# Source-ordered edge rows stored lane by lane in chunks of eight tiles, with the place computed on VectorE

### Which function is being tuned?

```python
# layer 1 (H = 256)
env = 0.5 * (cos(d * pi / CUTOFF) + 1.0) * (d < CUTOFF)
rbf = exp(-0.5 * ((d[:, None] - centers) / (abs(widths) + EPS_W)) ** 2)
r = rbf * env[:, None]
r = silu(r @ rbf_w1 + rbf_b1) @ rbf_w2 + rbf_b2
W = silu(r @ filt_w1 + filt_b1)
W = silu(W @ filt_w2 + filt_b2) @ filt_w3 + filt_b3
msg = (x[col] @ node_w + node_b) * W
agg = segment_sum(msg, row, num_segments=x.shape[0])
h = layernorm(x + agg) * ln_g + ln_b
x = layernorm(x + h * sigmoid(h @ gate_w + gate_b))
# layer 2: mean over the edges of w * x, forward for the first 128 columns, backward for the others
x = layernorm(x + concat(x_fwd, x_bwd))
```

### What does the change do?

A row of s_rows gets another place: within a chunk of 8 tiles, the row of lane l and tile j lies at 8 l + j, so that the eight rows that a lane loads are side by side. From the rank (tile number times 128 plus lane) VectorE takes the place with a copy to integers, three shift-and-mask instructions and two ORs. A chunk is then loaded as 8,384 bytes per lane. A blank tile is no longer 16 pieces copied from DRAM, but 128 rows written from SBUF with a stride of 8 rows; SyncE reads two numbers for its address.

```diff
-        s_v = s_rows.rearrange("(t p) f -> p t f", p=P)
+        s_spot = s_rows.rearrange("(l j) f -> l j f", j=PT)
+        s_chunk = s_rows.rearrange("(c l j) f -> l c j f", l=P, j=PT)
...
-            sp.dma_start(blank_s, tpl_s[:, :]).then_inc(blanks_out, 16)
...
+            def spots(lo, n):
+                return [nc.values_load_multi_w_load_instructions(
+                    spot[0:1, k, bass.ds(lo, n)], [mybir.EngineType.SP], min_val=0, max_val=most,
+                    skip_runtime_bounds_check_because="a tile of at most SR, taken apart")[1]
+                    for k, most in ((0, S8 * P - P), (1, PT - 1))]
+
             def blank_ends(lo, hi):
                 for j in range(lo, hi, GT):
-                    for r in fill_numbers(0, j, min(GT, hi - j), ST - 1):
-                        sp.dma_start(s_tiles[bass.ds(r, 1), :, :], s_blank).then_inc(fill_out, 16)
+                    for first_lane, j8 in zip(*spots(j, min(GT, hi - j))):
+                        sp.dma_start(s_spot[bass.ds(first_lane, P), bass.ds(j8, 1), :], tpl_s[:, None, :]
+                                     ).then_inc(fill_out, 16)
...
-                sp.dma_start(s_buf[b], s_v[:, bass.ds(c * PT, PT), :]).then_inc(s_in[b], 16)
+                sp.dma_start(s_buf[b][:, None, :, :], s_chunk[:, bass.ds(c, 1), :, :]).then_inc(s_in[b], 16)
...
-                A(adr[b][:, :], rank8[b % 2][:, :, 0], ACT.Copy).then_inc(rec_staged, 1)
+                A(adr[b][:, :], place[b % 2][:, 0, :], ACT.Copy).then_inc(rec_staged, 1)
...
                 V.tensor_reduce(rank8[b % 2][:, :, :].rearrange("p t f -> p (t f)"),
-                                prod.rearrange("p t (f n) -> p (t f) n", f=2), AX.X, ALU.add).then_inc(rank_done, 1)
+                                prod.rearrange("p t (f n) -> p (t f) n", f=2), AX.X, ALU.add).then_inc(placing, 1)
+                row, lane8, tile8 = (place[b % 2][:, k, :] for k in range(3))
+                dve.wait_ge(placing, 4 * g + 1)
+                V.tensor_copy(row, rank8[b % 2][:, :, 0]).then_inc(placing, 1)
+                dve.wait_ge(placing, 4 * g + 2)
+                V.tensor_scalar(lane8, row, P - 1, 3, ALU.bitwise_and, ALU.logical_shift_left)
+                V.tensor_scalar(tile8, row, 7, PT - 1, ALU.logical_shift_right, ALU.bitwise_and)
+                V.tensor_scalar(row, row, 10, 10, ALU.logical_shift_right, ALU.logical_shift_left).then_inc(placing, 1)
+                dve.wait_ge(placing, 4 * g + 3)
+                V.tensor_tensor(row, row, lane8, ALU.bitwise_or).then_inc(placing, 1)
+                dve.wait_ge(placing, 4 * g + 4)
+                V.tensor_tensor(row, row, tile8, ALU.bitwise_or).then_inc(rank_done, 1)
```

More of the change, by code:

```diff
@@ L20 @@
 SR = ST + NB
+S8 = -(-SR // 8)
 assert ST % 16 == 0 and G0 % 4 == 0
@@ L60, in build @@
     x1_half = nc.dram_tensor("x1_half", (NP, HALF), f32).ap()
-    s_rows = nc.dram_tensor("s_rows", (SR * P, RW), f32).ap()
+    s_rows = nc.dram_tensor("s_rows", (S8 * 8 * P, RW), f32).ap()
     d_rows = nc.dram_tensor("d_rows", ((SR + ST) * P, DW), f32).ap()
@@ L64, in build @@
     de_rows = nc.dram_tensor("de_rows", (2, EC * P), f32).ap()
-    blank_s = nc.dram_tensor("blank_s", (P, RW), f32).ap()
     blank_d = nc.dram_tensor("blank_d", (P, DW), f32).ap()
@@ L113, in build @@
         fill = sb("fill", [P, 2, NB + 3], i32)
+        spot = sb("spot", [P, 2, 2 * NB], i32)
+        place = [sb(f"place{k}", [P, 3, GT], i32) for k in range(2)]
         ends = sb("ends", [P, NB], i32)
@@ L136, in build @@
         rank8 = [sb(f"rank8{k}", [P, GT, 2]) for k in range(2)]
-        AW = 28200
+        AW = 27968
         arena = sb("arena", [P, AW])
@@ L230, in build @@
         tile_no = early(ST)
+        blank_tile = early(2 * NB).bitcast(i32)
         reached = early(ST)[0:NB, :].bitcast(bf16).rearrange("p (f t) -> p f t", f=2)
@@ L268, in build @@
         y_out = [sem(f"y_out{b}") for b in range(2)]
-        bases_set = sem("bases_set")
+        bases_set, placing = sem("bases_set"), sem("placing")
         hot_done, rank_mm, prod_done, rank_done = sem("hot_done"), sem("rank_mm"), sem("prod_done"), sem("rank_done")
@@ L318, in build @@
         xT_v = xT.rearrange("(k p) (c n) -> c p k n", p=P, c=CHUNKS)
-        s_v = s_rows.rearrange("(t p) f -> p t f", p=P)
+        s_spot = s_rows.rearrange("(l j) f -> l j f", j=PT)
+        s_chunk = s_rows.rearrange("(c l j) f -> l c j f", l=P, j=PT)
         d_v = d_rows.rearrange("(t p) f -> p t f", p=P)
-        s_tiles = s_rows.rearrange("(t a p) f -> t a (p f)", a=PIECES, p=P // PIECES)
         d_tiles = d_rows.rearrange("(t a p) f -> t a (p f)", a=PIECES, p=P // PIECES)
-        s_blank = blank_s.rearrange("(a p) f -> a (p f)", a=PIECES)[None, :, :]
         d_blank = blank_d.rearrange("(a p) f -> a (p f)", a=PIECES)[None, :, :]
@@ L409, in _ @@
                 y_step(c)
-            sp.wait_ge(blanks_out, 32)
+            sp.wait_ge(blanks_out, 16)
             def fill_numbers(f, lo, n, most):
@@ L426, in blank_rest @@
                 sp.dma_start(d_tiles[bass.ds(r, 1), :, :], d_blank).then_inc(tail_out, 16)
-                for f, v, tpl in ((0, s_tiles, s_blank), (1, d_tiles, d_blank)):
-                    r = fill_numbers(f, NB, 1, ST)[0]
-                    sp.dma_start(v[bass.ds(r + i, 1), :, :], tpl).then_inc(tail_out, 16)
+                first_lane, j8 = (v[0] for v in spots(i + NB, 1))
+                sp.dma_start(s_spot[bass.ds(first_lane, P), bass.ds(j8, 1), :], tpl_s[:, None, :]
+                             ).then_inc(tail_out, 16)
+                r = fill_numbers(1, NB, 1, ST)[0]
+                sp.dma_start(d_tiles[bass.ds(r + i, 1), :, :], d_blank).then_inc(tail_out, 16)
             def load_de(g, q, b):
@@ L1327, in starts @@
                 step(V.tensor_copy(fill[:, f, NB:NB + 1], start[:, NB - 1:NB]))
+                if f == 0:
+                    V.tensor_scalar(blank_tile[:, 0:NB], start[:, :], -1.0, None, ALU.add)
+                    step(V.tensor_scalar(blank_tile[:, NB:2 * NB], tile_no[:, 0:NB], start[:, NB - 1:NB], None, ALU.add))
+                    V.tensor_scalar(spot[:, 0, :], blank_tile[:, :], 3, 7, ALU.logical_shift_right,
+                                    ALU.logical_shift_left)
+                    V.tensor_scalar(spot[:, 1, :], blank_tile[:, :], PT - 1, None, ALU.bitwise_and)
                 V.tensor_scalar(fill[:, f, 0:NB], start[:, :], -1.0, None, ALU.add).then_inc(fill_set, 1)
```

### What does the profiler show before the change?

One profiled execution on the slowest core, in us unless ns is written; L12 is line 12 of the kernel. 1 busy time (PEld: TensorE's weight loads), 2 busy tenths in 40 slices (PEclk: granted clock), 3 DMA queues, 4 the chain that ended last, 5 costly groups with the idle time before them and its releaser, 6 DMA issues.

```text
span 4630.9 us, 75128 instructions
## 1 busy us (share of the span) xinstructions
PE 3520.2 (76%) x15915; PEld 2558.8 (55%) x15916; DVE 2396.1 (52%) x7014; ACT 1628.9 (35%) x4273; POOL 3397.0 (73%) x3664
## 2 busy tenths in 40 slices
PE   9999999999999999989999544444443555555554
PEld 6665555555555555557887444444442555555554
DVE  7656555655655655642337422222222866666667
ACT  5555555555555455446667211111110000000002
POOL 2777777777777777776774777777777777777776
PEclk9999999999999999999999555555555977777775
DMA  8444444444444444439993111111112534443443
GB/s 270 141 141 140 138 138 139 139 141 140 139 137 141 138 139 141 139 117 298 291 293 112 63 53 53 52 53 53 52 53 72 136 98 107 107 108 99 108 107 112
DMA packets 432904, 590.24 MB, mean 127 GB/s; under 512 B 65408, under 2 KB 349568, under 8 KB 431264
## 3 DMA queue, kind: packets, MB, share of 16 engines
q0 software_dynamic: 128512, 318.04, 22.2%
q1 hardware_dynamic: 304336, 271.57, 20.5%
HBM read 412.14 MB, written 197.28 MB: 132 GB/s over the span
## 4 chain that ended last, share of the span: by engine, by line
POOL 60%; issue 21%; PE 9%; DVE 5%; POOLq 2%; DMA 2%; SPq 1%; DVEq 0%; ACT 0%; ACTq 0%
POOL s_rows L556 16%; POOL d_rows L596 15%; POOL arena L614 15%; POOL arena L548 14%; PE ps L1108 7%; POOLq L327 1%; PE ps L1034 1%; DVE arena L1634 1%; POOLq L328 1%; DMA arena<-s_rows 0%; DVE arena L1418 0%; DVE arena L1623 0%; DVE stats L1520 0%; SPq L421 0%; DMA arena<-x_half,idx 0%
## 5 line engine op out<-in xcount | busy, mean ns | idle before, releaser
L596 POOL DMA_INDIRECT d_rows<-arena,adr x832 | 803.7, 966 | 299.4 <-issue 251.6
L548 POOL DMA_INDIRECT arena<-y_rows,idx x784 | 756.5, 965 | 295.8 <-issue 237.1
L556 POOL DMA_INDIRECT s_rows<-arena,adr x784 | 771.2, 984 | 243.1 <-issue 238.0
L614 POOL DMA_INDIRECT arena<-x_half,idx x800 | 759.6, 949 | 243.8 <-issue 237.7
L1164 PE MATMUL ps<-agg,arena 128*128 x1664 | 415.1, 428 | 489.4 <-ACT arena L813 482.9
L1034 PE MATMUL ps<-f3s,arena 128*128 128x256 f32 x3136 | 729.2, 386 | 31.4 <-ACT ps L693 26.4
L1023 PE MATMUL ps<-arena,f2s 128*128 128x512 f32 x1568 | 705.1, 592 | 0.4 <-ACT arena L665 0.4
L1217 PE MATMUL ps<-arena 128*128 128x128 f32 x1664 | 336.3, 365 | 479.4 <-DMA arena<-x_half,idx 419.3
L1034 PEld LDWEIGHTS ps<-f3s,arena 128*128 128x128 f32 x3136 | 584.1, 190 | 169.4 <-ACT ps L693 86.7
L1430 DVE TENSOR_TENSOR arena<-arena,ps 128x512 f32<-128x512 f32 x392 | 269.8, 688 | 776.8 <-PE ps L1034 764.7
L1164 PEld LDWEIGHTS ps<-agg,arena 128*128 128x128 f32 x1664 | 356.9, 317 | 541.4 <-issue 541.4
(11 more groups left out here) (225 smaller groups left out, 5034.1 us busy)
## 6 DMA issues: line engine op xcount, KB each, us to landing
arena<-s_rows SPq DMA_DIRECT2D x104, 1048.0 KB, 5.6
arena<-d_rows SPq DMA_DIRECT2D x52, 1040.0 KB
arena<-de_rows SPq DMA_DIRECT2D x392, 128.0 KB, 3.7
d_rows<-arena,adr POOLq DMA_INDIRECT x832, 2.3
s_rows<-blank_s SPq DMA_DIRECT2D x98, 131.0 KB
arena<-x_half,idx POOLq DMA_INDIRECT x800
arena<-y_rows,idx POOLq DMA_INDIRECT x784
s_rows<-arena,adr POOLq DMA_INDIRECT x784
```

The costliest lines, as they stand in the source:

```text
L548: pool.indirect_dma_start(gath[b][:, t, :], None, y_rows, bass.IndirectOffsetOnAxis(ap=idx[b][:, t:t + 1], axis=0)).then_inc(gathered[b], 16)
L556: pool.indirect_dma_start(s_rows, bass.IndirectOffsetOnAxis(ap=adr[b][:, t:t + 1], axis=0), msg[b][:, t, :], None).then_inc(scattered[b], 16)
L596: pool.indirect_dma_start(d_rows, bass.IndirectOffsetOnAxis(ap=adr2[b][:, t:t + 1], axis=0), drow[b][:, t, :], None).then_inc(scattered_d[ ...
L614: pool.indirect_dma_start(gath2[b][:, t, :], None, x1_half, bass.IndirectOffsetOnAxis(ap=places[:, at0 + t:at0 + t + 1], axis=0)).then_inc ...
```

### How long did it take before?

| | |
|---|---|
| median of 3 runs | 4634.63 us |
| profiled execution, its span | 4632.73 us, 4630.9 us |
| PE, DVE, ACT, POOL busy in the span | 3520.2, 2396.1, 1628.9, 3397.0 us |
| 1000 to 1900 us (stage 1): PE, DVE, ACT, POOL busy | 864.91, 532.92, 462.46, 685.45 us of 900; DMA 0.46, 139 GB/s |
| 2200 to 2300 us (stage 2): PE, DVE, ACT, POOL busy | 97.69, 30.73, 65.47, 70.63 us of 100; DMA 0.95, 291 GB/s |
| loads of s_rows chunks | 104 of 1048.0 KB, 5.6 us to landing (median) |

### What did the forecast say?

Stage 1 was taken as bound by GpSimd's 10.21 us per group, after the change by the TensorE and VectorE cycle at 10.80: 4634.6 + 113 (chain) + 6 (start) - 5 (aggregation) = 4749 us, between 4695 and 4805.

### What happened to the run time?

New time over old: 1.0314, so slower.

The changed kernel takes 4780.12 us (median of 4 runs, 4778.59 to 4780.72) against 4634.64 us measured beside it: ratio 1.0314, 95% interval 1.0302 to 1.0326. It is slower by 145.5 us. The forecast was 4749 us, in a range of 4695 to 4805.

What follows compares the result with a forecast made beforehand.

Steps and rivals of the forecast that it cites:

- Two cycles side by side: Stage 1: GpSimd's scatters and gathers take 10.21 us per group, the TensorE and VectorE cycle 9.78; the change makes GpSimd wait.
- The cost of the place by its own rows: Stage 1, VectorE, between reduction and one-hot: six small instructions, four ending a wait, add 1.02 us per group.
- The length of the chain's turn with the change: Stage 1, cycle through TensorE and VectorE: 9.78 + 1.02 = 10.80 us per group, costing 113 us over 192 groups.
- the 0.43 of the forecast: Stage 1: VectorE has about 0.43 us to spare per group before GpSimd's 10.21 us cycle is exceeded.
- The start: Before the last y store: 24 blank fills issued by SyncE, with more register loads and descriptors, cost some 6 us.
- Stage 2: Aggregation: same bytes in longer pieces, TensorE busy 97.69 of 100 us; faster loads give back perhaps 5 us.
- The way to the other side: Stage 1: place instructions overlap, adding under 0.43 us; GpSimd keeps 10.21, total 4630 us; within 0.2% given 0.05.

### Why was the prediction right in its mechanism and short in one term?

The main cause: the six instructions that turn a rank into a place stand on the chain that goes from layer 5 of one group through VectorE to layer 1 and layer 5 of another. They lengthen its turn, from a message product of one group to that of the next, by 1.14 us on average, 1.03 of it by their own rows, and about 0.38 of that was spare. The kernel before with only these instructions added, layout untouched, took 4780.66 us against 4780.12 of the changed kernel; the changed kernel with the same instructions moved to a place where VectorE idles took 4641.53.

**Two cycles side by side: right.** The forecast said that GpSimd's four scatters and four gathers set a pace of 10.21 us per group, that the chain through VectorE and TensorE takes just under it, and that the change makes the second the longer one. The two runs just told show that this is the cause. In the trace after, the chain from 1000 to 1100 us has left GpSimd, and GpSimd shows gaps of up to 2.4 us ahead of its scatters.

**The cost of the place by its own rows: right.** 1.02 us were forecast, 1.03 measured between the starts of reduction and one-hot. Each of the small instructions takes 0.16 to 0.17 us; they start 0.20 us apart where one waits for the one before, and 0.07 to 0.08 apart among the three shifts. The Trainium skill, "VectorE: DVE Perf Modes", section "The TRN2 errata", gives an fp32 tensor-tensor add as (N + 151) / 0.96 ns, checked there at N of 512 and 2048; an estimate by it for N = 4 is 161 ns, and the trace agrees, with means of 162 and 163 ns for the two ORs, which are int32.

**The length of the chain's turn with the change: too short, and this is the term that missed.** The forecast took the chain before as 9.78 us a turn, from four turns at the start that hold no branch back of VectorE's loop, and the change as 1.02 us in every turn, 10.80 together. The changed kernel takes 10.97. In the kernel before, the chain can be read in the loop too: until about 312 us layer 1 comes at the chain's own pace, and only then at GpSimd's, 10.0 to 10.3 us apart. TensorE's timeline of the kernel before (L1006 is layer 1, L1422 the last step of the radial basis):

```profile
155.12 0.70 PE L1006 MATMUL ps<-arena,w1d 128*128 128x256 f32 x2 [0.36 <-DVE arena L1422]
...
263.17 0.70 PE L1006 MATMUL ps<-arena,w1d 128*128 128x256 f32 x2 [0.19 <-DVE arena L1422]
273.11 0.70 PE L1006 MATMUL ps<-arena,w1d 128*128 128x256 f32 x2 [0.36 <-DVE arena L1422]
...
312.42 0.70 PE L1006 MATMUL ps<-arena,w1d 128*128 128x256 f32 x2 [0.31 <-DVE arena L1422]
```

Sixteen turns take 312.42 - 155.12 = 157.30 us, 9.83 each; most take 9.78, and the one in which the loop turns 9.94 (263.17 to 273.11). So 10.21 - 9.83 = 0.38 us were spare, not far from the 0.43 of the forecast. With the change the ordinary turn takes 10.84, which is 1.06 more, but the turn of the loop takes 11.3 to 11.4, about 1.4 more. On average that is 10.97 - 9.83 = 1.14 us where 1.02 were forecast, and the loss is 0.76 x 192 = 146 us where 113 were. Of the 0.17 us between 10.80 and 10.97, 0.05 are the chain before, 0.04 the ordinary turns, and 0.08 the turn of the loop, one in four. Most of what the loop's turn costs lies ahead of the first instruction behind it on VectorE: in the changed kernel it starts 1.65 us behind the one-hot's start (1043.52 to 1045.17) where 1.27 is usual, in the kernel before 1.31 (269.13 to 270.44) where 1.25 is (131.50 to 132.75). Why the loop's turn is dearer behind the place is not shown; with a single copy in the same spot it takes 10.48 us where the other turns take 10.07 to 10.21. That copy, which starts the one-hot 0.28 us later, left the kernel at 4631.5 us against 4634.63, so the spare time is real, and at least about 0.28 us.

**The start: about right where it was looked for, but another wait was left out.** 6 us were forecast for the blank tiles; the first gather came 5.2 us later (74.97 to 80.13). But the first scatter of the changed kernel waits for the last blank, and came at 108.66 instead of 99.50, 9.2 later. In the changed kernel this seems to hide behind the longer chain: with the six instructions alone and the first scatter at 99.75, the kernel took 4780.66 us, the same. With the instructions moved off the chain it shows: stage 2's first matmul is 8.9 us late (2101.95 to 2093.09), and 6.9 us of time remain.

**Stage 2: the direction right, the size too large.** Stage 2 is the aggregation. 5 us were to come back from faster loads; it shrank by 0.9 (148.2 us late at its first matmul, 147.3 at its last group). The loads land sooner, in 4.9 instead of 5.6 us, and use less of the DMA engines, 0.84 instead of 0.95 of them, but 64 matmuls take 14.31 us before and after. By estimate, the 31 us between 4749 and 4780 are 33 too few for the chain, 6 too many for a start that adds nothing behind the longer chain, and 4 too many given back here. That the last two nearly cancel is luck.

**The way to the other side** was that the place overlaps so well that it stays under the spare time. It did not: four of the six wait for the one before, and each of these starts 0.03 to 0.04 us after that one's end.

### What carries over to other kernels?

Where two cycles of nearly the same length run side by side, the busy shares of an engine say nothing of its room: VectorE was busy 533 of 900 us, yet could take only about 0.4 us more per group at one point of its order, and about 1 us at another. Before adding work, find where that engine already waits, and put the new instructions there, even at the price of handing the result over one group later. Read a cycle's length over whole passes of the loop, and do not take the price of the loop's turn as fixed: here its excess over an ordinary turn rose from 0.16 to about 0.5 us with the change. And a transfer made more efficient is worth little where a matmul sets the pace.

### What did the hardware show that was not expected?

- **A longer loop body can be dearer than more turns.** With VectorE's loop written out for eight groups instead of four, the kernel took 4881.12 us instead of 4780.12, with gaps such as one of 2.84 us ahead of the first instruction after a turn, 62.8 us in all, and 1.21 MB on the queue for instructions instead of 0.29. The Trainium skill, "Runtime: NRT & Kernel Launch", section "Instruction fetch mechanics", says that a taken branch whose target is not in the two pages of instructions held forces a fetch before the engine goes on. The trace agrees in kind, by the gap and the bytes.
- **The shorter issue was not the shorter loop.** SyncE issues a blank tile as 128 rows from SBUF in 0.337 us (median) where the copy of 16 pieces from DRAM took 0.497. The first eight blanks still take 7.08 us instead of 5.70. Between its two fours stand register loads of 0.30 and 1.11 us where one of 0.30 stood, and one of the eight issues took 1.44 us:

```profile
41.85 7.08 SPq L428 DMA_DIRECT2D s_rows<-tpl_s  x8
```
